# Batches 5 and 6 of a routed transformer block: their places worked out behind the statistics

### Which function is being tuned?

```python
h = _layernorm(x) * (1 + ca) + sa
x = x + ga * _L0_attn_ref(h, L0_attn_W)          # causal attention, keys and values from h
h = _layernorm(x) * (1 + cb) + sb
...
scores = sigmoid(xf @ gate_weight.T)             # 32 experts
...                                              # 4 of 8 groups, then the best 6 experts of a token
tw = tw / tw.sum() * 2.5
routed = sum(combine[:, e] * (silu(g_e) * u_e @ dn_e.T) for e in experts)
x = x + gb * (routed + shared_out)
```

### What does the change do?

In the iterations of batches 6 and 7, `place(b-1)` stood ahead of `output(2)`. It now stands where it stands in all other iterations: behind the statistics, the gating of the shared part and the row maxima of the next batch. In iteration 6 that is ahead of `add_share` and `first_table`; in iteration 7 it is ahead of `take_table` and `add_share`.

```diff
-                soon = isinstance(b, int) and b >= B - 2
+                soon = isinstance(b, int) and b >= B
                 if late:
                     read_ranks(b - 1, bank[2][:, 0:NT * E], bank[3][:, 0:E])
                     if soon:
                         place(b - 1, 1 - p)
...
                 statistics(b + 2, [b] if isinstance(b, int) and b >= B - 2 else [b, b + 2], range(2, NT))
                 if late:
                     gate_share(b - 1)
                 if more:
                     row_max(b + 1, 0)
                     row_max(b + 1, 1)
                 if late and not soon:
                     place(b - 1, 1 - p)
                 if not more:
                     take_table(1, bank[6], range(1), 0, FULL)
                 if late:
                     add_share(b - 1)
                 if isinstance(b, int) and b == B - 2:
                     first_table()
```

### What does the profiler show before the change?

The page is one execution under the profiler, slowest core; times in us unless marked ns, Lnnn a source line. Parts: engine busy times, 40 slices in busy tenths (PEclk is TensorE's granted clock), DMA queues, the critical chain, the costliest instruction groups (busy, mean ns, idle before and its releaser), DMA issues.

```text
span 727.5 us, 18618 instructions
## 1 busy us (share of the span) xinstructions
PE 671.5 (92%) x3390; PEld 528.6 (73%) x3391; DVE 414.9 (57%) x1489; ACT 376.3 (52%) x1179; POOL 418.1 (57%) x437
## 2 busy tenths in 40 slices
PE   5999999999999995999999989999998998989955
PEld 3665767666676754688788878888887877878844
DVE  5358787878787888556423223333264655645673
ACT  2454545353454532356666666666664655656630
POOL 1000276767676777777777776566564656545650
PEclk9999999999999998799999999999999999999986
DMA  5797032323232336766777775555687898787846
GB/s 177 272 354 235 27 121 103 122 96 124 100 120 104 121 120 206 279 210 212 229 247 238 244 246 172 180 179 180 220 302 248 267 325 285 241 270 222 286 167 224
DMA packets 85199, 146.82 MB, mean 202 GB/s; under 512 B 13827, under 2 KB 67485, under 8 KB 84896
## 3 DMA queue, kind: packets, MB, share of 16 engines
q1 hardware_dynamic: 60576, 87.02, 37.7%
q0 software_dynamic: 19968, 55.09, 20.4%
q10 hardware_dynamic: 4608, 4.20, 1.7%
HBM read 81.85 MB, written 68.59 MB: 207 GB/s over the span
## 4 chain that ended last, share of the span: by engine, by line
PE 59%; DMA 11%; DVE 9%; issue 7%; SPq 4%; ACT 2%; DVEq 1%; POOL 1%; POOLq 0%; ACTq 0%
PE bank L860 16%; PE bank L893 8%; DMA hT<-sorted_dram 7%; PE bank L688 7%; PE bank L849 4%; PE bank L695 3%; PE bank L652 3%; PE bank L642 3%; DMA y_dram<-h,place 3%; PE bank L753 3%; PE bank L729 2%; PE bank L872 2%; PE bank L812 2%; PE bank L669 2%; PE bank L904 1%
## 5 line engine op out<-in xcount | busy, mean ns | idle before, releaser
L591 POOL DMA_INDIRECT y_dram<-h,place x224 | 226.1, 1009 | 134.3 <-issue 69.3
L562 POOL DMA_INDIRECT sorted_dram<-late,pos x192 | 188.7, 983 | 153.9 <-issue 136.7
L860 PE MATMUL bank<-gu_s,V 128*128 x896 | 235.3, 385 | 0.7 <-ACT V L1045 0.7
L860 PEld LDWEIGHTS bank<-gu_s,V 128*128 128x128 f32 x896 | 153.8, 192 | 14.8 <-issue 1.1
L893 PE MATMUL bank<-dn_s,h2T 128*128 x448 | 134.4, 382 | 0.2 <-ACT h2T L1057 0.2
L1065 ACT COPY h<-bank 128x256 f32<-128x256 f32 x224 | 83.5, 373 | 76.5 <-PE bank L893 59.2
L1051 ACT ACTIVATE h2T<-bank 128x128 f32<-128x128 f32 x224 | 62.9, 281 | 62.7 <-PE bank L860 62.5
L893 PEld LDWEIGHTS bank<-dn_s,h2T 128*128 128x128 f32 x448 | 85.4, 191 | 12.6 <-issue 0.8
L1045 ACT COPY V<-bank 128x256 f32<-128x256 f32 x224 | 84.5, 378 | 10.7 <-PE bank L849 10.7
L872 PE MATMUL bank<-ident,h2T 128*128 128x128 f32 x224 | 62.3, 278 | 3.6 <-DVE h2T L1483 3.6
L1057 ACT COPY h2T<-bank 128x128 f32<-128x128 f32 x224 | 63.3, 283 | 2.1 <-PE bank L872 2.1
(11 more groups left out here) (187 smaller groups left out, 956.7 us busy)
## 6 DMA issues: line engine op xcount, KB each, us to landing
hT<-sorted_dram SPq DMA_DIRECT2D x84, 152.0 KB
KT<-sorted_dram SPq DMA_DIRECT2D x84, 152.0 KB
late<-y_dram SPq DMA_DIRECT2D x14, 768.0 KB
gu_s<-guT SPq DMA_DIRECT2D x2, 4096.0 KB, 28.2
shared<-y_dram SPq DMA_DIRECT2D x7, 768.0 KB, 5.5
ga_all<-y_dram SPq DMA_DIRECT2D x7, 768.0 KB
sorted_dram<-pad SPq DMA_DIRECT2D x33, 152.0 KB
V<-sorted_dram SPq DMA_DIRECT2D x28, 152.0 KB
```

Source lines behind the costliest of these rows:

```text
L562: g.indirect_dma_start(out=sorted_dram[:, :], out_offset=bass.IndirectOffsetOnAxis(ap=pos[p][:, t, j:j + 1].bitcast(U32), axis=0), in_=row ...
L591: g.indirect_dma_start(out=y_dram[:, :], out_offset=bass.IndirectOffsetOnAxis(ap=dest[n][:, 0:1].bitcast(U32), axis=0), in_=yb[n], in_offs ...
L860: last = mm(bank[2 + n % 2][:, 0:2 * I], xgT[n % 2][:, P * k:P * (k + 1)], gu_s[:, k, bass.ds(e, 1), :].rearrange("p a n -> p (a n)"), sta ...
```

### How fast was the old version?

| what | value |
|---|---|
| median of 3 runs | 725.97 us (723.91 to 732.05) |
| time of the profiled execution | 729.25 us |
| its span | 727.5 us |
| PE busy | 671.5 us (92%) |
| DVE busy | 414.9 us (57%) |
| ACT busy | 376.3 us (52%) |
| POOL busy | 418.1 us (57%) |
| `sorted_dram` scatters (POOL) | 192, 983 ns each |
| `y_dram` scatters (POOL) | 224, 1009 ns each |
| granted TensorE clock, mean | 0.975 of full |

### What was expected?

The prediction took VectorE's own chain from about 252 to 287 us, and GpSimd's unbroken queue of scatters in the first blocks, as the bounds. Its terms summed as 726 + 6 + 3 = 735 us, range 728 to 741.

### What happened to the run time?

The kernel now needs 0.92% more time.

| what | before | after |
|---|---|---|
| median | 727.99 us (723.01 to 734.14, 16 runs) | 735.62 us (729.3 to 740.91, 16 runs) |
| ratio | 1 | 1.0092, 95% interval 1.0065 to 1.012 |
| span of the profiled execution | 727.5 us | 733.4 us |
| PE busy | 671.5 us | 677.0 us |
| POOL busy | 418.1 us | 419.0 us |

The medians are over all 16 runs and the ratio is that of the fast runs alone, which is why it is smaller than the quotient of the medians, 1.0105. The ratio times 728 us is 6.7 us (4.7 to 8.7): slower by 0.9%. The two traces are already 1.18 us apart where the programs are still alike: a turn of normalized tiles on TensorE, one iteration ahead of the first `place` that moved, starts at 208.01 us before and at 209.19 us after.

A forecast was written before the change was run, and what follows sets the result against it.

The forecast's parts named there:

- The queue loses its lead.: On GpSimd, batch 6's first scatter starts 6.4 us late, near 291.1 us; the first block's moves to about 321.9.
- The places cancel in VectorE's chain, 0.4 us remain.: In VectorE's chain, a 2.9 us place leaves iteration 7, one enters iteration 6; first stage ends 0.4 us later.
- TensorE gets no further than a few blocks ahead, so 6 us are lost for good.: In the blocks, TensorE stays only a few blocks ahead of VectorE, so 6 us of delay are lost for good.
- 3 us for the clock behind that idle time.: In the first blocks, TensorE's idle time is long enough to lower its clock, costing an estimated 3 us.
- The strongest way to the other side: In the first blocks, TensorE's work and eight buffers hide GpSimd's delay, giving 727 us; no separate chance given.

### Why was the prediction right, and where its steps missed?

The prediction was 735 us, slower by 9 us, and 735.62 us was measured; before was 727.99 us in the same comparison and not the 726 from which the forecast counted, so the loss was 6.7 us (4.7 to 8.7). The direction held, and the loss was three quarters of the 9 us. That the time itself was hit within 1 us is in part luck, for the forecast started 2 us too low and added 2.3 us too much. The terms need correction.

The main cause of the slowdown is that GpSimd's queue of scatters stood idle ahead of the blocks, for 9.06 us, waiting for row numbers that VectorE now computes later, in a kernel in which that queue sets the pace from about block 16 to block 64. From 250 us to block 64 the queue had 2.78 us of idle time before and 9.06 after, 6.3 more, and the scatter of block 64 came 6.2 us later. With VectorE's program untouched, six added scatters (7.6 us of work) made the kernel 4.6 us slower when put ahead of block 0 and 5.8 us slower when put between blocks 23 and 48, and six scatters only moved from ahead of block 0 to blocks 23 to 48 made it 6.8 us slower.

*The queue loses its lead.* The forecast was that batch 6's scatters start later, and those of the blocks with them. Right, and the strongest part. The forecast had batch 6's row numbers at 290.8 us and its scatters 6.4 us late, all else following without a gap. The trace has them written at 293.53 and the scatters at 294.62, which is 8.7 us later when the 1.18 us by which the traces differ anyway is taken off. The missing 2.3 us are 1.7 us by which the row numbers came later than forecast, the size of what the clock cost in iteration 7 (below), and 0.6 us between the row numbers and the scatter that starts on them. The first block's scatter came 8.9 us late for the 6.4 forecast.

*The places cancel in VectorE's chain, 0.4 us remain.* One place of 2.9 us leaves that chain and one enters it, so the first stage was to end 0.4 us later. The durations cancelled, the total did not: the blocks began 1.75 us later. TensorE waited 4.46 us instead of 1.66 for the shared part's rows in iteration 7, the clock fell, and eight matmuls took 5.40 us instead of 3.70. The forecast looked for the clock only in the first blocks. It had lengthened VectorE's chain in iteration 6 by 2.9 us, at a point where TensorE was already waiting, and a longer idle time of TensorE follows from that as well.

*TensorE gets no further than a few blocks ahead, so 6 us are lost for good.* The 6 us are of the right size, 6.2 us at block 64, but the reason was the wrong one, and the size was helped by luck: the queue was taken as unbroken, while before it had 2.78 us of gaps behind the first block's scatter, which took in part of a delay of 8.9 us and not of 6.4. At block 8 VectorE did wait, 6.55 us, and TensorE idled only 2.38 us of it, for its work there lay some 2.8 us behind VectorE's. The rest was not hidden: it stayed in the queue over the next 56 blocks, in which eight blocks take 14.17 us where they come with 11 scatters, while behind them eight take 13.0 us. With batch 6's place moved alone a wait of 6.54 us at block 8 went with a loss of 0.9 us (-1.9 to 3.9), and with six scatters added between blocks 23 and 48 there was no wait at block 8 and a loss of 5.8 us.

*3 us for the clock behind that idle time.* Mis-sized as a term of its own. The forecast added 3 us for the time that TensorE would run at the lower clock in the first blocks. The clock fell at 329 us for about 3 us, as forecast, but no 3 us show up in the sum: the scatter of block 64 came 6.2 us late, no more than the 6.3 us that the queue stood idle longer. Without this term the forecast loss would have been 6 us, and 6.7 were measured. That TensorE's slower stretch lay in time in which it had to wait for GpSimd anyway is the likely reason; no run took the clock's fall away alone.

*The strongest way to the other side*, that buffers and TensorE's work hide the delay and the kernel takes 727 us, did not come about. Buffers can hide a delay of an engine that catches up afterwards, and from block 16 to block 64 the queue had only 0.74 us of gaps before in which to do so.

### What carries over to other kernels?

Before work is moved away from one engine's path, look at what the engine behind it does from there on: where its queue has next to no gaps for the next hundred microseconds, buffers do not make up for idle time now. Here eight buffers lay in between, and 6.3 us more of idle time went with 6.7 us lost. Read such a queue by its gaps and not by its busy share: in this kernel 0.96 us of work every 1.26 us was a full one. A wait that grows with the change is not yet its price; adding the same delay elsewhere in the queue tells whether it is the wait or the queue that costs.

### What did the runs show that was not expected?

Moving six scatters of batch 6 from ahead of block 0 to blocks 23 to 48, which was meant to bring time back, made the kernel before 6.8 us slower (ratio 1.0093, 1.0048 to 1.0138) with the same work in total: GpSimd stood idle for 10.07 us until block 64 instead of 2.78.

A fixed piece of TensorE's work, the eight matmuls of the shared part, took 5.40 us behind an idle time of 4.46 us with the change, 6.76 us behind 4.47 with batch 5's place moved alone, and 3.70 us behind 1.66 before. The same idle time gave two prices for the clock, 1.7 and 3.1 us. What tells them apart is not shown by these runs.

The time from the end of block 0's scatter to the moment that VectorE goes on was 3.5 us before (315.51 + 1.00 to 320.01), 1.7 us with the change (325.60 + 1.00 to 328.27), and 1.7 us both with batch 6's place moved alone and with six scatters added ahead of block 0. In the microsecond of that scatter the DMA engines were busy for 0.93 of the time before and for 0.46 in the three others, so a fuller DMA may be the reason; no run tests it. Of the 1.22 us that VectorE stood idle at block 8 before, 0.65 us stand there also in the four kernels in which it waited for no scatter, so that the wait proper was about 0.6 us.
